# Graph layer on one core: GpSimd's scatters wait for the gathers issued just ahead, and gathers run 19 groups ahead instead of 22

## The edit

Before the scatters of group g, GpSimd waits until the gathers of group g + LEAD - 1, which it issued just before, have landed. LEAD, the number of groups by which a gather runs ahead of the scatter that it follows, is 19 and not 22. With LEAD 19 the gathers behind scatter g wait until TensorE has turned group g + 1; with 22 it was group g + 4. The 18 gather buffers and 10 `q` buffers stay as they are.

```diff
-LEAD = 22
+LEAD = 19
...
                 for g in range(X_SRC, LEAD):
                     gather_src(g)
                 pool.wait_ge(s_fill, 16 * len(FILL_BLOCKS))
                 for g in range(GROUPS):
+                    h = g + LEAD - 1
+                    if X_SRC <= h < GROUPS:
+                        pool.wait_ge(s_gathered[h % X_SRC], 16 * TILES * (h // X_SRC + 1))
                     scatter(g)
                     gather_src(g + LEAD)
```

## What the kernel has to compute

```python
row, col = src, dst
edge_input = concatenate([x[row], x[col], edge_attr])          # 128 + 128 + 16
h    = silu(edge_input @ eW1 + eb1)
m_ij = silu(h @ eW2 + eb2)
agg  = segment_sum(m_ij, row, num_segments=N)
update = silu(concatenate([x, agg]) @ nW1 + nb1) @ nW2 + nb2
out = layernorm(x + (x + update))
```

## The kernel as it stood

| what | value |
|---|---|
| time, median of 3 runs (lowest, highest) | 1606.64 us (1605.42, 1616.59) |
| the profiled execution: its time, its span | 1607.62 us, 1606.1 us |
| busy: PE, PEld, DVE, ACT, POOL | 81%, 55%, 58%, 28%, 65% of the span |
| granted clock of TensorE over the span | 0.926 |
| q0, the software queue: packets, MB, share of 16 engines' span | 25088, 52.23, 10.6% |
| q1, a hardware queue | 110020, 162.78, 31.2% |
| VectorE's busy tenths, slices 24 to 31 of 0 to 39 (40.15 us each) | 4 5 5 5 7 7 7 4 |
| GpSimd's busy tenths, the same slices | 6 6 6 5 4 3 4 4 |
| idle of GpSimd before the gathers (L340), all told, ended by | 282.4 us; PE psum L476 146.1 |
| idle of GpSimd before the scatters (L381), ended by | 194.8 us; issue 113.4, DVE q L776 81.4 |
| idle of VectorE before the copy to q (L776), ended by | 468.8 us; remote 435.9 |

### Profiler output for the unedited kernel

One profiled execution on the slowest core, in us unless ns is written; L12 is line 12 of the kernel. 1 busy time (PEld: TensorE's weight loads), 2 busy tenths in 40 slices (PEclk: granted clock), 3 DMA queues, 4 the chain that ended last, 5 costly groups with the idle time before them and its releaser, 6 DMA issues.

```text
span 1606.1 us, 24603 instructions
## 1 busy us (share of the span) xinstructions
PE 1302.8 (81%) x7491; PEld 884.0 (55%) x7491; DVE 938.3 (58%) x2976; ACT 443.7 (28%) x766; POOL 1046.9 (65%) x956
## 2 busy tenths in 40 slices
PE   1008878888888888888888888888999699999996
PEld 1004445444544544454554454545666499999995
DVE  9104455455545545545555554555777478888886
ACT  0001111111111111111111111111221177777776
POOL 8763666666666666666666666665434477888885
PEclk9558999999999999999999999899999899999998
DMA  9994333333333333333333333333333399999996
GB/s 379 407 412 154 97 105 97 100 100 105 101 100 104 97 104 101 101 102 103 101 102 98 105 98 107 93 103 95 111 99 101 127 357 381 386 384 386 384 382 227
DMA packets 156842, 284.94 MB, mean 177 GB/s; under 512 B 28046, under 2 KB 92322, under 8 KB 156708
## 3 DMA queue, kind: packets, MB, share of 16 engines
q1 hardware_dynamic: 110020, 162.78, 31.2%
q10 hardware_dynamic: 21600, 68.32, 10.6%
q0 software_dynamic: 25088, 52.23, 10.6%
HBM read 188.31 MB, written 94.91 MB: 176 GB/s over the span
## 4 chain that ended last, share of the span: by engine, by line
PE 31%; DVE 29%; another core or an unknown queue 27%; issue 8%; SPq 3%; DMA 1%; POOL 0%; ACT 0%; ACTq 0%; POOLq 0%
DVE junk L761 14%; PE psum L549 8%; DVE onehot L753 6%; PE psum L559 6%; PE psum L546 5%; DVE pick L743 4%; DVE xsT L734 2%; PE psum L488 2%; PE psum L502 1%; PE psum L505 1%; PE psum L514 1%; PE psum L530 1%; PE psum L525 1%; PE psum L518 1%
## 5 line engine op out<-in xcount | busy, mean ns | idle before, releaser
L340 POOL DMA_INDIRECT x_src<-x_d,idx_src x392 | 392.0, 1000 | 282.4 <-PE psum L476 146.1
L381 POOL DMA_INDIRECT table<-q,pos x392 | 399.8, 1020 | 194.8 <-issue 113.4
L776 DVE COPY q<-psum 128x512 f32<-128x512 f32 x98 | 67.8, 692 | 468.8 <-remote 435.9
L761 DVE CUSTOM_DVE_ANT_0 junk<-onehot,psum 128x625 f16<-128x625 f16 x392 | 299.3, 800 | 67.2 <-PE psum L505 57.8
L502 PE MATMUL psum<-onehot,after 128*128 128x512 f16 (+1 forms) x780 | 180.9, 316 | 159.9 <-DVE rank L761 158.2
L488 PEld LDWEIGHTS psum<-pick,window 128*128 128x128 f32 x1568 | 204.0, 202 | 107.4 <-issue 61.6
L488 PE MATMUL psum<-pick,window 128*128 128x128 f32 x1568 | 200.5, 283 | 45.5 <-DMA window<-x_d 45.5
L502 PEld LDWEIGHTS psum<-onehot,after 128*128 128x128 f16 x780 | 54.7, 100 | 287.2 <-issue 272.9
L505 PE MATMUL psum<-onehot,before 128*128 128x512 f16 (+1 forms) x784 | 185.7, 322 | 0.0
L441 POOL TENSOR_TENSOR rstd<-var_eps,minus_half 128x5 f32<-128x5 f32 (+1 forms) x79 | 134.0, 1697 | 71.5 <-DVE var_eps L821 71.5
L590 ACT ACTIVATE hT<-psum,b_e 128x512 f32<-128x512 f32 x98 | 67.3, 687 | 360.3 <-remote 170.2
(11 more groups left out here) (92 smaller groups left out, 1524.9 us busy)
## 6 DMA issues: line engine op xcount, KB each, us to landing
window<-x_d SPq DMA_DIRECT2D x392, 128.0 KB
slots_in<-table SPq DMA_DIRECT2D x79, 528.0 KB, 6.3
table<-empty ACTq DMA_DIRECT2D x9, 4224.0 KB
x_in<-x_d SPq DMA_DIRECT2D x78, 320.0 KB, 5.0
xT_in<-xT_d SPq DMA_DIRECT2D x78, 320.0 KB
out<-y_out ACTq DMA_DIRECT2D x78, 320.0 KB, 5.3
place<-place_dram SPq DMA_DIRECT2D x98, 128.0 KB
x_src<-x_d,idx_src POOLq DMA_INDIRECT x392
```

Of the source, the lines that this page charges most:

```text
L340: pool.indirect_dma_start(rows, None, x[:, :], bass.IndirectOffsetOnAxis(ap=idx[:, g * TILES + t:g * TILES + t + 1], axis=0)).then_inc(don ...
L381: pool.indirect_dma_start(table[:, :], bass.IndirectOffsetOnAxis(ap=pos[:, g * TILES + t:g * TILES + t + 1], axis=0), q[g % Q][:, t, :], None,
L761: V.tensor_tensor_reduce(out=junk[t % 2][:], in0=onehot[g % 2][:, t, :], in1=p_rank[t % 2], scale=-step if t % 2 else step, scalar=0.0, op ...
```

## Forecast, written ahead of the run

The prediction took a backlogged software queue together with GpSimd's issue to set the pace: 1606.6 + 120 for the new hole (79 x 1.5) - 10 for a slow stretch ending sooner, about 1715 us, range 1560 to 1765.

## Timing with the edit

Run time went up by 2.7%.

The kernel with the change took 1651.76 us (median; 1646.58 to 1659.52), the one before 1608.73 us on the same chips: ratio 1.0266, 95% interval 1.0241 to 1.0291. That is slower by 43 us; the prediction had 108 us.

A forecast was written before the change was run, and what follows sets the result against it.

The forecast's parts named there:

- The software queue carries a backlog, and VectorE waits for a late scatter: Alternating stretch: VectorE's 5.56 us wait is for the scatter ten groups back; queue and GpSimd's issue set the 12.06 us pace.
- The new wait is a hole on the path, 1.5 us on top: Before each group's scatters GpSimd cannot issue for one landing, 1.5 to 2 us; over 79 groups 120 us more.
- both branches: If the queue takes 12.06 us for eight DMAs, the hole adds 120 us; if issue sets pace, period stays near 12.
- The shorter lead moves scatters earlier, worth up to the 1.92 us idle: Per group, earlier scatters remove lateness, worth at most GpSimd's 1.92 us idle; most of the hole stays unreturned.
- Some 10 us back because the slow stretch ends sooner: After the last gather, the slow stretch ends sooner, perhaps 10 us less in the whole kernel.
- The other side: Drained queue lands in about 1.4 us, VectorE never waits, group 11.65 us, kernel 1565 us; faster by over 1% 0.28.

## Review

### Why the direction of the prediction was right and its size wrong

Forecast was 1715 us, 108 us more, with the new wait for the gathers' landing adding a hole of 1.5 us to each of 79 groups. Measured were 1651.76 against 1608.73 us, 43 us more (ratio 1.0266, 1.0241 to 1.0291). The direction came out partly by luck: neither the backlog nor the hole on top that it was derived from is there.

**The main cause.** In the stretch where gathers and scatters alternate, a group costs GpSimd's eight indirect DMAs (about 10 us) and one hole. The hole is a sum of waits. Before: 1.40 us until the news of TensorE's held matmuls is out (615.00, the last DMA having ended at 613.60), 0.25 until that of the transposes that free the gathers' buffer, 0.26 until the first gather starts. The change moved the hole from ahead of the gathers to ahead of the scatters and made it 2.85 us where it was 2.05; the row of eight got 0.2 to 0.3 us shorter (9.87 against 10.14 us in one group of each), the period went from 12.15 to 12.73 us, 79 x 0.58 = 46 us, of which the ends of the loop give some back. Two things lengthen the hole:

- The shorter lead puts VectorE's newest copy to `q` on the path. With 22 the row of eight started with gathers that wait for TensorE's transposes, and the scatters came after them, when their copy was long made. With 19 the gathers never wait and the scatters wait for VectorE's copy of 0.69 us, just started (1.4 + 0.69 + 0.27 us). LEAD 19 alone took 1624.42 against 1603.72 us, 20.7 us, with a hole of 2.36 us; with the scatters held one event behind, so that they don't need the newest copy, LEAD 19 took 1610.09 us.
- The added wait pushes the wait for that copy off the DMA onto a separate instruction. The DMA carries only one wait, now that for the landing. In the trace after, the separate instruction ends at 618.99 us and the scatter starts at 619.76, 0.77 us later; where the DMA itself waits for the copy it starts 0.27 us behind it. The hole is 0.49 us longer than with LEAD 19 alone (2.85 against 2.36), the row 0.2 us shorter, the period 0.28 us longer: 79 x 0.28 = 22 us, the other half. That the displacement is the cause rests on this 0.5 us, seen in all groups of the three kernels in which the late wait is displaced, and in none where it is on the DMA; no run put the late wait back on the DMA with the landing wait kept. The landing is not the cost: with the added wait turned to gathers that had landed a group earlier, the kernel took 1660.18 us (ratio 1.0314, 1.0269 to 1.0359), no less than with the change. And the two parts need each other: the landing wait with LEAD 22 took 1602.71 us, no different from before, since the copy is then long made and the displaced wait costs 0.04 us.

**"The software queue carries a backlog, and VectorE waits for a late scatter": wrong.** The last landings that the trace keeps stand 1.15 to 1.7 us behind the last scatter's or gather's end in the medians of all kernels, 3.1 us at most, so no backlog shows. VectorE's copy waits for TensorE's matmuls alone. Its wait of 5.56 us was news of matmuls that had ended at 609.51 and whose semaphore changed at 615.00, together with four later ones in 0.25 us, 1.4 us after GpSimd's eighth DMA. When GpSimd issued twelve in a row the copy was 9.6 us late; with a row of four over the matmuls' end (LEAD 19 alone with lagged scatters, in the tail) 1.4 us, and with no DMA beside them 0.04. With a pause put in the middle of the scatters the copies moved into that pause (48 of 70). VectorE's slow slice after the last gather had been read as a backlog that drains; that slice holds the 11.19 us of idle time behind the one long row of twelve.

**"The new wait is a hole on the path, 1.5 us on top": the step that failed.** The length of the hole was well estimated: with the landing wait alone it is 2.00 us, 1.7 from the last gather's end to the last landing and 0.27 to the scatter's start. (Its source was not: the 1.4 us were the time to TensorE's news, not a landing.) But GpSimd already had one hole of 1.92 us a group. The prediction named both branches (on top of it, or in its place) and took the first as likelier. It was the second, 1.5 us a group priced where there is nothing: with the landing wait alone GpSimd waited 2.03 us in each of 76 groups, the old hole shrank to 0.34 us, and the time stayed. The old hole was no slack of GpSimd's own; it was the time in which TensorE's held news got out (1.4 us) and came back as a released wait (0.5 us in the group shown), and the landing wait of 2 us ran beside it. What the change did cost, 0.58 us a group, came from the newest copy and the displaced wait above, which the prediction's sum left out.

**"The shorter lead moves scatters earlier, worth up to the 1.92 us idle": wrong in sign.** Earlier scatters are scatters that wait for a fresher copy. It cost 20.7 us.

**"Some 10 us back because the slow stretch ends sooner": right in size, by luck.** The slow stretch is three groups longer, not shorter: 36.5 us more at 12.15 us each, less 20.7 us in the tail. What gives 10 us back is the first scatter, 25.7 us earlier.

**The other side (1565 us, the copy never waits once the queue is drained): did not come.** The copy was 5.02 us behind its matmuls after, 4.95 before; there was no backlog to drain. The Trainium skill, page "Perfetto Trace Analysis", section "DMA Instruction — SWDGE (GPSIMD)", says that the recorded end of such a DMA is the end of descriptor generation, not of the data's move. The trace agrees (last landings 1.15 to 1.7 us behind the recorded end). That makes the last landing a natural guess for what lets TensorE's news out, but with LEAD 19 alone the news of the copy's matmuls came before the last kept landing in 52 of 54 groups (medians 1.37 and 1.66 us after the last gather's end).

**What stays open.** Why some of TensorE's semaphore updates are held while GpSimd has indirect DMAs under way, why those of matmuls that end early in the row are not (0.04 us at the third or fourth DMA, 0.9 to 3.9 us for the next), and what lets them go 1.4 us after the row; the last landing is not it. Also why the scatter starts 0.77 us after its separate wait has ended, where 0.27 us is usual; only that it does so with the landing long past is shown. The added wait written behind the wait for the copy, which should leave that one on the DMA, wasn't tried.

### What to carry to other kernels

Before pricing a new wait, look for the hole that the engine already has in each round, and ask whether the new wait will replace it or follow it: here 2 us of waiting for a landing were free, and a wait that never held anything up came with some 2% (a kernel 3.1% slower than before, 1.1% of it the shorter lead). Where there is a choice, keep the wait that comes last on the instruction that needs it, and let the early ones stand ahead (here the DMA then started 0.27 and not 0.77 us after the event; the changed kernel was not measured with its waits in that order); and don't shorten a lead so far that the first operation of a row needs the newest result. Where a consumer seems to wait for "an unknown queue", compare the time at which its semaphore changed with the recorded end of the producer, before a queue is blamed.

### What was not expected of the hardware

- While GpSimd issued eight indirect DMAs in a row, the completions of TensorE's matmuls that ended at the third or fourth of them reached ScalarE within 0.04 us, those that ended in the second half came late: the one that VectorE's copy needs 1.4 us after the row had ended, up to 6 us late, with four others within 0.25 us. Behind twelve in a row it was 9.6 us late. Two of VectorE's updates in the midst of the row were on time.
- That news came before the last DMA had landed: 1.37 us after the last gather's end, the last kept landing at 1.66 us.
- A pause of 1.7 us in that row, made by a wait, made the kernel 0.7% faster (0.9908 to 0.9960).
- With an always satisfied wait written first, the late wait stood on an instruction of its own, and the indirect DMA behind it started 0.77 us after it and not 0.27; the period went from 12.46 to 13.03 us.
